# Expert bias terms: a plain fp32 product of six rows in place of a split product of eighteen

### What is the reference?

```python
# D = H = 128, E = 6 experts, top 2; x is 8 x 1024 x 128, adj 8 x 1024 x 1024, all fp32
x = x + gin(layernorm(x), adj)        # ((1 + eps) x + adj @ x) -> 128x256 relu -> 256x128
f = layernorm(x)
p = softmax(relu(f @ router_w1 + router_b1) @ router_w2 + router_b2)
top_w, top_i = top_k(p, 2);  g = softmax(top_w)
h1 = relu(f @ expert_w1[e] + expert_b1[e])
h2 = relu(h1 @ expert_w2[e] + expert_b2[e])
x = x + sum over the two chosen e of g[e] * (h2 @ expert_w3[e] + expert_b3[e])
```

### Which lines change?

The gates are summed once, in fp32, into six columns; their high part and low part are no longer made. Six rows go to device memory in place of 18, and one read in place of two brings them back. The bias terms stay whole, without their split in the setup. The four matmuls of `expert_biases` take six rows of plain fp32 in place of 32 rows of fp32r.

```diff
@@ buffers
-        cT = sb("cT", [P, E])
-        cT_hi = sb("cT_hi", [P, E], F32R)
-        cT_stack = sb("cT_stack", [P, P])
-        c_stack = sb("c_stack", [P, P], F32R)
+        cT = sb("cT", [P, P])
+        c_rows = sb("c_rows", [E, P])
-        gT_stack = sb("gT_stack", [SEL, 2, TN], F32R)
+        gT_rows = sb("gT_rows", [E, 2, TN])
-        gate_dram = nc.dram_tensor("gate_rows", [2, 3 * E, TN], F32).ap()
+        gate_dram = nc.dram_tensor("gate_rows", [2, E, TN], F32).ap()
@@ write_gates, read_gate_parts, read_gates
-                    src = gatesT[32 * q:32 * q + 3 * E, t % 2].rearrange("p (k i) -> p k i", i=32)
+                    src = gatesT[32 * q:32 * q + E, t % 2].rearrange("p (k i) -> p k i", i=32)
-
-                for to, n in ((0, 2 * E), (2 * E, E)):
-                    sp.dma_start(gT_stack[to:to + n, t % 2, :].bitcast(F32), gate_dram[t % 2, 0:n, :]) \
-                        .then_inc(s_gst[t % 2], 16)
+                sp.dma_start(gT_rows[:, t % 2, :], gate_dram[t % 2]).then_inc(s_gst[t % 2], 16)
-                rows = gate_dram[t % 2:t % 2 + 1, 2 * E + 2 * i:2 * E + 2 * i + 2, :].rearrange("a e n -> a (e n)")
+                rows = gate_dram[t % 2:t % 2 + 1, 2 * i:2 * i + 2, :].rearrange("a e n -> a (e n)")
@@ gate_parts
-                whole, high = gates[:, :, 2 * E:3 * E], gates[:, :, 0:E]
-                parts = Steps(dve, s_rs2, t)
-                v_.reduce_sum(whole, both, AX)
-                with nc.allow_low_precision(reason="the high part of a split"):
-                    high_done = v_.reduce_sum(high.bitcast(F32R), both, AX)
-                parts.then(high_done)
-                TT(gates[:, :, E:2 * E], whole, high, ALU.subtract).then_inc(s_gates, 1)
+                v_.reduce_sum(gates[:, :, 0:E], both, AX).then_inc(s_gates, 1)
@@ split_bias_terms, copy_bias_terms
-                steps = Steps(dve, s_c, 0)
-                steps.then(TT(cT[:, :], z2[0][:, 0:E], eb3_col, ALU.add))
-                steps.then(v_.tensor_copy(cT_hi[:, :], cT[:, :]))
-                TT(cT_stack[:, 2 * E:3 * E], cT[:, :], cT_hi[:, :].bitcast(F32), ALU.subtract)
-                v_.tensor_copy(cT_stack[:, 0:E], cT_hi[:, :].bitcast(F32))
-                v_.tensor_copy(cT_stack[:, E:2 * E], cT_hi[:, :].bitcast(F32)).then_inc(s_c, 1)
+                TT(cT[:, 0:E], z2[0][:, 0:E], eb3_col, ALU.add).then_inc(s_c, 1)
-                v_.tensor_copy(c_stack[:, :], z2[1][:, 0:P]).then_inc(s_c, 1)
+                v_.tensor_copy(c_rows[:, :], z2[1][0:E, 0:P]).then_inc(s_c, 1)
@@ expert_biases
-                pe.wait_ge(s_gst[t % 2], 32 * (t // 2 + 1))
+                pe.wait_ge(s_gst[t % 2], 16 * (t // 2 + 1))
-                    last = mm(acc[:, n], gT_stack[:, t % 2, n], c_stack[0:SEL, :], start=False, stop=(k == KT - 1),
+                    last = mm(acc[:, n], gT_rows[:, t % 2, n], c_rows[:, :], start=False, stop=(k == KT - 1),
@@ bias_terms_in_rows
-                pe.wait_ge(s_c, 3)
-                nc.tensor.transpose(z2[1][:, 0:P], cT_stack[:, :], ident[:, :]).then_inc(s_setup_pe, 1)
+                pe.wait_ge(s_c, 1)
+                nc.tensor.transpose(z2[1][:, 0:P], cT[:, :], ident[:, :]).then_inc(s_setup_pe, 1)
```

More of the change, by code:

```diff
@@ L178, in build @@
         s_rs = sem("routing_steps")
-        s_rs2 = sem("gate_steps")
         s_lgd = sem("less_max_ready")
@@ L531, in _ @@
             v_.memset(gates[:, :, :], 0.0).then_inc(s_setup, 1)
-            v_.memset(gT_stack[:, :, :].bitcast(F32), 0.0).then_inc(s_setup, 1)
+            v_.memset(gT_rows[:, :, :], 0.0).then_inc(s_setup, 1)
             v_.memset(ln_eps[:, :], LN_EPS).then_inc(s_setup, 1)
-            v_.memset(cT_stack[:, :], 0.0).then_inc(s_setup, 1)
+            v_.memset(cT[:, :], 0.0).then_inc(s_setup, 1)
             v_.memset(pr[:, :, :], -1.0).then_inc(s_setup, 1)
@@ L1080, in expert2 @@
                     if e == 0:
-                        pe.wait_ge(s_c, 4)
+                        pe.wait_ge(s_c, 2)
                         pe.wait_ge(s_wlo, 4)
```

### What does the profiler show before the change?

One profiled execution on the slowest core, in us unless ns is written; L12 is line 12 of the kernel. 1 busy time (PEld: TensorE's weight loads), 2 busy tenths in 40 slices (PEclk: granted clock), 3 DMA queues, 4 the chain that ended last, 5 costly groups with the idle time before them and its releaser, 6 DMA issues.

```text
span 452.1 us, 7902 instructions
## 1 busy us (share of the span) xinstructions
PE 424.0 (94%) x2414; PEld 355.2 (79%) x2414; DVE 353.0 (78%) x1017; ACT 328.7 (73%) x771; POOL 302.9 (67%) x267
## 2 busy tenths in 40 slices
PE   3488978999999999999999999999999999999996
PEld 3234657788888888888888888888888888887886
DVE  2357987989699897979798897979798895656843
ACT  1429877698878879798878779788878786566541
POOL 0417985988777886878787887878887865512221
PEclk9689899999999999999999999999999999999999
DMA  8999949968485867769684867769595123232261
GB/s 196 223 221 225 218 102 229 215 203 180 129 207 129 228 128 228 141 203 197 184 188 111 236 131 229 136 209 191 191 197 169 40 65 129 59 113 65 106 197 48
DMA packets 78054, 74.55 MB, mean 165 GB/s; under 512 B 9352, under 2 KB 71580, under 8 KB 78012
## 3 DMA queue, kind: packets, MB, share of 16 engines
q1 hardware_dynamic: 75282, 72.73, 65.5%
q10 hardware_dynamic: 2730, 1.32, 1.3%
HBM read 69.25 MB, written 4.78 MB: 164 GB/s over the span
## 4 chain that ended last, share of the span: by engine, by line
PE 71%; DMA 8%; DVE 7%; SPq 7%; issue 2%; POOL 2%; ACT 2%; ACTq 0%; POOLq 0%
PE bank L996 15%; PE bank L1097 14%; PE bank L997 14%; PE bank L998 14%; PE bank L1039 6%; DMA raw<-adj 5%; PE bank L1009 4%; DMA gate_all<-gate_rows 3%; SPq L297 3%; PE bank L1062 2%; SPq L250 2%; PE bank L1106 2%; PE bank L1046 1%; DVE h2e L617 1%; DVE weighed L664 1%
## 5 line engine op out<-in xcount | busy, mean ns | idle before, releaser
L441 POOL TENSOR_TENSOR adj_lo<-adjT,adj_hi 128x512 fp32r<-128x512 f32 x112 | 144.6, 1295 | 23.7 <-ACT adj_hi L788 23.7
L448 POOL TENSOR_TENSOR h1e_lo<-h1e,h1e_hi 128x512 fp32r<-128x512 f32 x48 | 62.8, 1309 | 65.4 <-ACT h1e L899 65.3
L617 DVE SCALAR_TENSOR_TENSOR h2e<-bank,neg_eb,gate_all 128x512 f32<-128x512 f32 x96 | 70.0, 729 | 34.6 <-DMA gate_all<-gate_rows 24.3
L553 DVE STREAM_TRANSPOSE adjT<-raw 128x512 f32<-128x512 f32 x128 | 86.7, 692 | 10.9 <-POOL raw L417 5.9
L1097 PEld LDWEIGHTS bank<-e_sb,h2e 128*128 128x128 f32 x768 | 92.1, 192 | 3.0
L1097 PE MATMUL bank<-e_sb,h2e 128*128 128x128 f32 x768 | 93.7, 275 | 0.0
L898 ACT ACTIVATE h1e_hi<-bank,bias_cols 128x512 fp32r<-128x512 f32 x96 | 65.7, 684 | 37.2 <-PE bank L998 37.0
L788 ACT ACTIVATE adj_hi<-adjT 128x512 fp32r<-128x512 f32 x112 | 68.2, 625 | 1.7 <-DVE adjT L553 1.7
L899 ACT ACTIVATE h1e<-bank,bias_cols 128x512 f32<-128x512 f32 x96 | 65.3, 680 | 0.0
L996 PE MATMUL bank<-adj_hi,xn_lo 128*128 128x512 f32 x112 | 46.9, 419 | 1.3 <-POOL adj_lo L441 1.2
L607 DVE TENSOR_TENSOR h1e_lo<-h1e,h1e_hi 128x512 fp32r<-128x512 f32 x48 | 39.5, 823 | 6.9 <-ACT h1e L899 6.5
(11 more groups left out here) (116 smaller groups left out, 794.6 us busy)
## 6 DMA issues: line engine op xcount, KB each, us to landing
raw<-adj SPq DMA_DIRECT2D x60, 512.0 KB, 9.4
gate_all<-gate_rows SPq DMA_DIRECT2D x48, 512.0 KB, 5.2
x<-x SPq DMA_DIRECT2D x16, 256.0 KB, 3.1
y_out<-y SPq DMA_DIRECT2D x16, 256.0 KB, 2.4
x_perm<-x SPq DMA_DIRECT2D x60, 64.0 KB, 2.1
raw<-adj ACTq DMA_DIRECT2D x4, 256.0 KB, 7.5
raw<-adj SPq DMA_DIRECT2D x4, 256.0 KB, 7.9
gate_rows<-gatesT SPq DMA_DIRECT2D x64, 9.0 KB
```

Of the source, the lines that this page charges most:

```text
L441: nc.gpsimd.tensor_tensor(adj_lo[:, n % SLOTS, :], adjT[:, n % RING, :], adj_hi[:, n % SLOTS, :].bitcast(F32), ALU.subtract).then_inc(s_ad ...
L448: nc.gpsimd.tensor_tensor(h1e_lo[:, e % 2, :], h1e[:, e % 2, :], h1e_hi[:, e % 2, :].bitcast(F32), ALU.subtract).then_inc(s_h1lo["pool"], 1)
L553: v_.transpose(adjT[:, n % RING, :].rearrange("p (k i) -> p k i", i=32), src).then_inc(s_tp, 1)
L617: v_.scalar_tensor_tensor(out=h2e[:, e % 2, :], in0=z2[e % 2][:, :], scalar=neg_eb2[:, e:e + 1], in1=gate_all[:, t % 2, e, :], op0=ALU.max ...
```

### How fast was the old version?

| | before |
|---|---|
| time, median of 3 (lowest to highest) | 453.21 us (453.16 to 455.53) |
| profiled execution, time / span | 453.85 us / 452.1 us |
| PE, PEld busy | 424.0 us (94%), 355.2 us (79%) |
| DVE, ACT, POOL busy | 353.0 us (78%), 328.7 us (73%), 302.9 us (67%) |
| chain that ended last | PE 71%, DMA 8%, DVE 7%, SPq 7% |

### What did the forecast say?

TensorE's matmuls were taken to bound the kernel from the first tiles to the last but one; 5.6 us for the product less 2.0 (setup) and 0.8 (tail) made +2.8 us, 456.0 us, range 451.5 to 459.5 us.

### Faster or slower?

| | before | after |
|---|---|---|
| time, median (lowest to highest) | 453.19 us (453.0 to 455.53) | 475.73 us (472.15 to 479.46) |
| profiled execution, time / span | 453.85 / 452.1 us | 472.15 / 470.3 us |
| PE, PEld busy | 424.0, 355.2 us | 443.7, 372.6 us |
| DVE, ACT, POOL busy | 353.0, 328.7, 302.9 us | 346.2, 329.3, 302.2 us |
| mean granted TensorE clock | 0.985 | 0.956 |

What follows compares the result with a forecast made beforehand.

Steps and rivals of the forecast that it cites:

- TensorE bounds the kernel in the middle: From the first tiles to the last but one, TensorE's matmuls bound the kernel; VectorE has some 7 us to spare.
- The product takes 0.30 to 0.45 us more per tile: `expert_biases` takes 0.89 us, +0.30 us per tile, up to +0.45 if a switching cost stays; 16 tiles: say 5.6 us.
- Six rows in place of 32 shorten nothing: Bias product: six rows shorten none of its eight records, since the logits' eight six-column records still take 0.79 us.
- Setup gives back 2.0 us: Setup: chain runs through the bias terms' split (0.99 us) and tile 0's low gates (0.83 us); about 2 us come off.
- The rival: Bias product of six rows costs no more, setup and tail give 2.8 us: 450.4 us; faster by over 0.5%: 0.14.
- The tail gives back 0.8 us: Last tile: h2 waits 2.99 us for broadcast gates; less VectorE work and one read fewer give back about 0.8 us.

### Why was the prediction wrong?

It forecast +2.8 us, 456.0 us in all (451.5 to 459.5), and the kernel took 475.73 us. The way was right, the size was not. The main cause of the slowdown is that the bias product now uses six rows of TensorE: with nothing else changed than zero rows up to 32 the kernel took 462.5 us where the changed one took 474.8 us on the same chip, beside 453.7 us for the kernel before, so 12.3 of the 21.1 us hang on it, by way of TensorE's clock: its mean over an execution was 0.978 to 0.984 with 32 rows and 0.948 to 0.965 with six. Most of the other 8.8 us is that the product has eight records in place of four.

- *TensorE bounds the kernel in the middle.* This held for the busy time: PE was busy without a gap from 120 to 420 us after the change. What VectorE and the queue lost there showed only in two waits for broadcast gates that are gone, 1.0 us together, which the forecast did not have. With the six rows multiplied in one fp32r pass, and every other saving of the change kept, the kernel took 455.6 us beside 455.0 us before it.
- *The product takes 0.30 to 0.45 us more per tile.* The mechanism was right, eight records in place of four (a plain fp32 matmul shows as two), and the upper end nearly so: the product measured 1.08 us, 0.49 us more, since what four records of few rows held above 4 x 0.111 us (0.59 us) stays. Sixteen tiles make 7.8 us where 5.6 us were put down. The product alone turned to plain fp32, with the old 32 rows and all else as before, made the kernel 1.2% slower: 461.0 us beside 455.0 us.
- *Six rows in place of 32 shorten nothing.* True of the product itself, which takes 1.08 us with six rows and with 32. But the forecast counted on the full granted clock in the middle and so put what the six rows do to the clock at nothing, without a reason. This is the step that failed. In six tiles of the profiled execution the granted clock falls to 1.2 GHz behind the product, the matmuls start 0.43 us apart in place of 0.23 us, and each such tile loses 1.57 us, 9.4 us together. It is not the fp32 form that does it (461.0 us with the old 32 rows, no fall), nor the lighter VectorE and queue (456.9 us with 128 rows, no fall), nor six rows in four fp32r records (455.6 us, no fall after the setup): it takes six rows and eight records. The logits, eight records of six columns that start 1.6 us ahead of the product, may have a part in it: with the product moved to 3.7 us behind their start the clock stayed up until near the end, where the two stand 1.6 us apart again, and the kernel took 463.6 us. But in eight other tiles of the changed kernel the two are as close, or closer, without a fall; what picks the six tiles stays open. That logits and product together are a thin stretch of work, without an idle gap in the profile, is an argument from these runs and not shown by itself. The setup of the kernel before has a fall like it, which could have been read there: logits and a product of one column follow each other from 47.4 to 49.7 us, with PE busy, and the clock falls at 49.6 us. The Trainium skill, "TensorE: Matmul & The Clock Gate", section "HAM oscillation — how this bites in real kernels", ties such falls to idle gaps of TensorE; the trace differs here, with PE busy for all of 240 to 300 us at a granted clock of 0.94, and the measurement decides.
- *Setup gives back 2.0 us.* It failed in sign: tile 0's product starts 1.9 us later (99.35 against 97.47 us). VectorE's work was shorter, but the chain no longer ran through it. It ran through a read of x (44.36 us, 7.67 us long), GpSimd and nine wide matmuls at half clock (0.43 us apart) to an adjacency load, which started at 67.29 in place of 64.88 us and took 13.29 in place of 13.83 us. Over the whole kernel the adjacency loads took longer to land. The issues of them by queue (KB each, median us to landing), before:

```profile
raw<-adj SPq DMA_DIRECT2D x60, 512.0 KB, 9.4
raw<-adj ACTq DMA_DIRECT2D x4, 256.0 KB, 7.5
```

and after:

```profile
raw<-adj SPq DMA_DIRECT2D x60, 512.0 KB, 9.9
raw<-adj ACTq DMA_DIRECT2D x4, 256.0 KB, 8.3
```

  All profiles with the changed kernel's buffers show 9.8 to 10.3 us and 8.2 to 8.5 us; the product alone in plain fp32, with the old buffers, shows 9.4 and 7.7 us. The buffers declared ahead of `raw` take 48 bytes per partition less after the change, so `raw` may lie at another offset. Whether this is the cause was not tried. Tile 0's product starts at 98.7 to 101.7 us in all six profiles with these buffers, and at 97.3 and 97.4 us in the two with the old ones.
- *The rival was a product of six rows that costs no more than the one before, so that the kernel gets faster.* It did not come: eight records took 0.89 us even with 128 rows, in place of the 0.59 us of before.
- *The tail gives back 0.8 us.* This held: from tile 13's product to the end it is 0.6 us more, with three products of +0.49 us in it, so 0.9 us came back; the wait for the broadcast gates fell from 2.99 to 2.23 us.

### What carries over to other kernels?

Here a short product on TensorE was priced by its records, not by its rows (1.08 us for eight of 6 or of 32 rows), and fewer rows can cost: where the rows are free, fill both operands up with zeros to 128, which here took 1.005 times the kernel before where six rows took 1.044 to 1.048 times. Before thinning a product, look at what stands next to it: behind a thin one, with another thin one close ahead of it, the clock fell for the wide matmuls that followed, in six tiles of sixteen and in a stretch that shows PE busy at 100%. So read the granted clock by stretch beside the busy share, and compare the spacing of equal matmuls before and behind the change.

### What did the runs show of the hardware?

- TensorE's clock fell to 1.2 GHz with no idle gap in the profile, behind 0.79 us of six-column records and 1.08 us of six-row records that start 1.6 us apart, in six of twelve tiles with this spacing; with 32 or 128 rows in the second it stayed at 2.4 GHz in all tiles from 120 us on.
- Eight plain fp32 records of 128 columns took 0.89 us with 128 rows and 1.08 us with 6 or 32, and the stretch behind them was 0.2 us longer with few rows. Their weight loads differ by hardly anything, 187 ns for 6 or 32 rows and 192 ns for 128. The Trainium skill, "TensorE: Matmul & The Clock Gate", section "LDWEIGHTS (loading the stationary operand)", says: "A 32×128 weight load takes the same time as a 128×128 weight load"; the trace agrees, with 187 ns for 32 rows and 192 ns for 128. The eight records start 0.11 us apart in both forms. But with few rows the first starts 0.33 us behind the start of the matmul before it in place of 0.23 us, the second 0.21 us behind the first, and the next weight load, of 128 rows, 0.20 us behind the start of the last record; behind the last record of 128 rows it starts within 0.01 us. So nearly all of the 0.4 us per tile (25.81 against 25.41 us) comes with the going over from 128 rows to few and back.
